# Eleven pairs of lead, five pairs of edge one-hots, rows added in threes, an earlier look-up: a two-layer graph kernel on one core

### What does this kernel compute?

```python
q, k, v = (feat @ W.T + b for each of q, k, v)            # 8 heads of 32
score = clip(einsum('ehd,ehd->eh', q[dst], k[src]) / sqrt(32), -10, 10)
alpha = exp(score - max) / segment_sum(exp(score - max), dst)
wv = segment_sum(alpha * v[src], dst)                     # pass one
x  = feat + wv @ Wp.T + bp
h  = layernorm(x) * g + b
x  = layernorm(feat + x + gelu(h @ W1.T + b1) @ W2.T + b2)
z  = x[src] @ Ws.T + x[dst] @ Wt.T                        # pass two
e  = where(z >= 0, z, 0.2 * z) @ Wattn.T
alpha = exp(e) / segment_sum(exp(e), src)[src]
agg = segment_sum(x[src] * alpha, dst)                    # pass three
out = layernorm(x + agg @ Wfc.T + bfc)
```

### Which lines change?

In pass one TensorE expands 11 pairs ahead of the sums instead of 9, and the edge one-hots have five places (three in `onehot`, two in `tr`) instead of three. In pass two VectorE adds three pairs' rows in a run, then attends to three pairs, where it took turns pair by pair before; the denominators' matmuls stand behind the last three pairs instead of the last five. In pass three TensorE's look-up stands after pair 7 instead of pair 9, and `low_onehots` stands between the two halves of `weighted` instead of behind them.

```diff
@@ -36,7 +36,7 @@
 PAIRS = G // 2
 SLOTS = S // 2
 FLIGHT = 5
-AHEAD = 9
+AHEAD = 11
 LEAD = 5
 RING = 3
 R = 2 * RING
@@ -197,6 +197,7 @@
         xs = msg[:].rearrange("p j c -> p (j c)")[:, 0:NB * C].rearrange("p (s c) -> p s c", s=NB)
         hn = sb("hn", [P, NB, C])
         tr = sb("tr", [P, NB, KC, P])
+        hot_pairs = [onehot[:, 2 * i:2 * i + 2, :] for i in range(RING)] + [tr[:, RING + i] for i in range(FLIGHT - RING)]
         xt = tr
         stats0 = prod[:, 2, 0:6 * NB].rearrange("p (s n) -> p s n", s=NB)
         mv0 = prod[:, 2, 6 * NB:8 * NB].rearrange("p (s n) -> p s n", s=NB)
@@ -498,7 +499,7 @@
         def target_rows(it):
             return wide[:, it % 2 * NB:(it % 2 + 1) * NB, 0:CW]
 
-        ZS = steps(["dots", "low", "masked", "kept", "added"])
+        ZS = steps([*(f"attended{p}" for p in range(PAIRS - 1)), "dots", "low", "masked", "kept", "added"])
         DS = steps(["ex", "part0", "left1", "part1", "left2", "part2"])
         feats = ring
         weights = room[:, 0:G * P].rearrange("p (j n) -> p j n", j=G)
@@ -965,8 +966,8 @@
                 if p == EARLY and earlier is not None:
                     pe.wait_ge(nd, earlier * ND + NDS["acc"])
                 into = pa if p < EARLY else px[:, FLIGHT]
-                for i, j in enumerate(flight(p)):
-                    mm = pe.matmul(into[:, 0:C + H], onehot[:, j, :], sums_in[:, 2 * (p % FLIGHT) + i, :], start=(p % EARLY == 0 and i == 0), stop=True,
+                for i in (0, 1):
+                    mm = pe.matmul(into[:, 0:C + H], hot_pairs[p % FLIGHT][:, i, :], sums_in[:, 2 * (p % FLIGHT) + i, :], start=(p % EARLY == 0 and i == 0), stop=True,
                                    skip_group_check=True)
                 mm.then_inc(summed, 1)
 
@@ -1115,8 +1116,9 @@
                         top_transposed()
                     if second and p == 4:
                         top_spread()
-                    if earlier is not None and p >= PAIRS - HALVES:
-                        denominators(earlier, p - (PAIRS - HALVES))
+                    if earlier is not None and p >= PAIRS - RING:
+                        for g in range(2 * (p - PAIRS + RING), min(2 * (p - PAIRS + RING) + 2, HALVES)):
+                            denominators(earlier, g)
 
             pe.wait_ge(t_ready, 1)
             pe.matmul(pn[:, 0:3 * W], zeros[:, 0:P], zeros[:, P:P + 3 * W], start=True, stop=True, skip_group_check=True)
@@ -1176,7 +1178,7 @@
                         agg_carried(v)
                     if earlier is not None and p == 6:
                         out_projected(earlier)
-                    if p == 9:
+                    if p == EARLY - 1:
                         look(v + 1)
 
             pe.wait_ge(ea, 1)
@@ -1216,6 +1218,7 @@
                 act.sem_inc(far[L], 1)
                 act.sem_inc(hot_t[L], 1)
             act.sem_inc(hot[0], RING)
+            act.wait_ge(xt_used, W)
 
             def node_distances(L, v, h):
 
@@ -1240,8 +1243,8 @@
             def edge_onehots(v, p):
 
                 act.wait_ge(far_e, v * PAIRS + p + 1)
-                act.wait_ge(summed, v * PAIRS + p + 1 + FLIGHT - RING)
-                act.activation(onehot[:, places(p), :], away[:, places(p), :], ACT.Relu, bias=1.0, scale=-1.0).then_inc(hot[0], 1)
+                act.wait_ge(summed, v * PAIRS + p + 1)
+                act.activation(hot_pairs[p % FLIGHT], away[:, places(p), :], ACT.Relu, bias=1.0, scale=-1.0).then_inc(hot[0], 1)
 
             def exps(v, p):
 
@@ -1774,13 +1777,14 @@
                     for i in (0, 1):
                         ins = dve.scalar_tensor_tensor(out=prod[:, p % 3, i * C:i * C + C], in0=zbuf[:, 2 * (p % FLIGHT) + i, 0:C], scalar=0.0, in1=attn_high,
                                                        op0=ALU.max, op1=ALU.mult, accum_out=dots[:, 0, 2 * p + i:2 * p + i + 1])
-                    if p == PAIRS - 1:
-                        ins.then_inc(zs, 1)
-
-                rows(0)
+                    ins.then_inc(zs, 1)
+
+                for p in range(RING):
+                    rows(p)
                 for p in range(PAIRS):
-                    if p + 1 < PAIRS:
-                        rows(p + 1)
+                    if p > PAIRS - RING:
+                        dve.wait_ge(zs, v * len(ZS) + ZS[f"attended{p - RING}"])
+                        dve.sem_inc(dve_seen, 1)
                     attend(p)
                     if second and p == 0:
                         dve.wait_ge(shift_pe, 1)
@@ -1791,6 +1795,12 @@
                     if earlier is not None:
                         for step in WEIGHED.get(p, []):
                             weighed(earlier, step)
+                    if p % RING == 0:
+                        for q in range(p + RING, min(p + 2 * RING, PAIRS)):
+                            if q >= FLIGHT:
+                                dve.wait_ge(zs, v * len(ZS) + ZS[f"attended{q - FLIGHT}"])
+                                dve.sem_inc(dve_seen, 1)
+                            rows(q)
 
                 def at(name):
                     return v * len(ZS) + ZS[name]
@@ -1986,8 +1996,8 @@
                 weighted(range(EARLY))
                 if earlier is not None:
                     late_added(earlier)
+                low_onehots(v + 1)
                 weighted(range(EARLY, PAIRS))
-                low_onehots(v + 1)
                 high_onehots(v + 1)
                 if earlier is not None:
                     output(earlier)
```

### What does the profiler show before the change?

How to read it: one execution, slowest core, us unless ns; L and a number is a source line. 1 busy time by engine, 2 the same in 40 slices (tenths; PEclk the granted TensorE clock), 3 DMA queues, 4 the chain that set the end, 5 groups by cost and what they waited for, 6 DMA issues and landing times.

```text
span 3056.2 us, 52711 instructions
## 1 busy us (share of the span) xinstructions
PE 2264.7 (74%) x9841; PEld 1717.7 (56%) x9842; DVE 2146.2 (70%) x6477; ACT 1175.1 (38%) x2751; POOL 1995.8 (65%) x1970
## 2 busy tenths in 40 slices
PE   6677787777877786999656666666655665989998
PEld 3455666655655565777434444444444444777776
DVE  5477777777777777222366766766666666999998
ACT  0266666666666664444322222222222210111111
POOL 0377777777777777500377777777777773666674
PEclk8799999999999998999877777777777776999999
DMA  5677777777777777111488888888888887888786
GB/s 189 208 228 233 232 233 228 234 230 224 228 232 232 231 229 210 59 44 63 140 254 257 259 258 256 258 257 259 257 258 256 257 259 233 269 279 276 260 275 215
DMA packets 358619, 691.82 MB, mean 226 GB/s; under 512 B 77381, under 2 KB 239935, under 8 KB 358570
## 3 DMA queue, kind: packets, MB, share of 16 engines
q0 software_dynamic: 134784, 425.63, 46.8%
q1 hardware_dynamic: 212122, 249.76, 25.9%
q10 hardware_dynamic: 11664, 15.87, 1.5%
HBM read 593.54 MB, written 97.52 MB: 226 GB/s over the span
## 4 chain that ended last, share of the span: by engine, by line
PE 31%; DMA 26%; DVE 18%; issue 14%; POOL 7%; DVEq 2%; ACT 1%; SPq 1%; POOLq 0%; ACTq 0%
PE ps_px L957 12%; DMA sb_w<-narrow_rows,sb_idx 7%; DMA sb_ring<-kv_rows,sb_idx 4%; DVE sb_room L1983 4%; DMA sb_ring<-proj_rows,sb_idx 3%; DMA sb_slots<-kv_rows,sb_idx 3%; PE ps_px L1049 3%; PE ps_pn L1098 3%; DMA sb_room<-kv_rows,sb_idx 3%; PE ps_px L1060 3%; DMA sb_xwm<-kv_rows,sb_idx 2%; POOL sb_ring L827 2%; PE ps_px L969 2%; PE ps_pa L969 2%; DVE sb_score L1572 2%
## 5 line engine op out<-in xcount | busy, mean ns | idle before, releaser
L957 PE MATMUL ps_px<-sb_room 128*128 x3240 | 985.6, 439 | 198.2 <-DVE sb_low_dots L1768 177.4
L957 PEld LDWEIGHTS ps_px<-sb_room 128*128 128x128 f32 x3240 | 676.7, 219 | 392.0 <-DVE sb_low_dots L1768 256.0
L827 POOL DMA_INDIRECT sb_ring<-proj_rows,sb_idx x324 | 311.8, 962 | 326.5 <-PE ps_px L957 239.1
L1225 ACT ACTIVATE sb_room<-sb_bits,sb_nn_tab 128x768 f32<-128x768 int16 x270 | 251.9, 933 | 636.5 <-PE ps_px L957 481.9
L827 POOL DMA_INDIRECT sb_ring<-kv_rows,sb_idx x324 | 327.1, 1010 | 195.0 <-issue 160.0
L827 POOL DMA_INDIRECT sb_w<-narrow_rows,sb_idx x324 | 319.0, 984 | 98.7 <-issue 75.8
L969 PE MATMUL ps_pa<-sb_wide,sb_onehot 128*128 128x264 f32 x864 | 256.0, 421 | 113.3 <-DVE sb_wide L1582 102.5
L1098 PE MATMUL ps_pn<-sb_room 128*128 128x75 bf16 x810 | 131.1, 311 | 229.1 <-DVE sb_room L1752 229.1
L969 PE MATMUL ps_px<-sb_wide,sb_onehot 128*128 128x264 f32 x756 | 213.0, 406 | 117.4 <-DVE sb_wide L1582 115.7
L1237 ACT ACTIVATE sb_bits<-sb_iota_w,sb_ndst_f 128x128 bf16<-128x128 f32 x810 | 276.7, 388 | 13.3 <-ACT sb_iota_w L1258 7.1
L1775 DVE SCALAR_TENSOR_TENSOR sb_prod<-sb_wide,ps_pa 128x256 f32<-128x256 f32 x750 | 280.1, 412 | 0.0
(11 more groups left out here) (283 smaller groups left out, 3993.8 us busy)
## 6 DMA issues: line engine op xcount, KB each, us to landing
sb_bits<-dst_short SPq DMA_DIRECT2D x280, 192.0 KB, 5.0
x_edges<-sb_ring SPq DMA_DIRECT2D x54, 768.0 KB, 4.4
sb_slots<-x_edges SPq DMA_DIRECT2D x54, 768.0 KB
x_edges<-sb_slots SPq DMA_DIRECT2D x27, 768.0 KB
sb_w<-x_edges SPq DMA_DIRECT2D x27, 768.0 KB, 5.1
sb_msg<-lo_rows SPq DMA_DIRECT2D x28, 576.0 KB, 6.9
kv_rows<-sb_slots ACTq DMA_DIRECT2D x25, 256.0 KB, 2.2
sb_ring<-kv_rows,sb_idx POOLq DMA_INDIRECT x324, 4.9
```

The costliest lines, as they stand in the source:

```text
L827: pool.indirect_dma_start(out=out[:, i, :], out_offset=None, in_=rows, in_offset=bass.IndirectOffsetOnAxis(ap=idx[:, 2 * p + i:2 * p + i + ...
L957: mm = pe.matmul(into, hots_t[:, 2 * p + i, :], flat(visit_rows[:, bass.ds(parity, 1), 0:width]), start=True, stop=True)
L1225: act.activation(hots_t[:, half(h), :], drow[:, h], ACT.Abs, bias=nn_tab[:, bass.ds(v, 1)]).then_inc(far[L], 1)
```

### How long did it take before?

| | before |
|---|---|
| time, median of 3 (us) | 3058.93 (3053.07 to 3064.71) |
| the profiled execution: its own time / its span (us) | 3057.97 / 3056.2 |
| busy: PE / VectorE / GpSimd / ScalarE (us) | 2264.7 / 2146.2 / 1995.8 / 1175.1 |
| granted TensorE clock, mean, share of full speed | 0.886 |
| pass one, roughly | 75 to 1210 us |
| node-wise layers between | 1210 to 1440 us |
| pass two, roughly | 1440 to 2540 us |
| pass three, roughly | 2560 to 3050 us |

### Did it help?

The kernel now needs 1.6% more time.

| | before | after |
|---|---|---|
| time, median of 10 runs each (us) | 3063.25 (3053.07 to 3074.13) | 3112.07 (3100.31 to 3125.68) |
| ratio to before, 95% interval | | 1.0155 (1.0131 to 1.0179) |
| span of the profiled execution (us) | 3056.2 | 3118.5 |
| last copy of pass one's early sums starts at (us) | 1199.4 | 1202.6 |
| last dots of pass two are added at (us) | 2531.7 | 2538.4 |

The change makes the kernel 49 us slower by the medians. In the two profiled executions the span grew by 62.3 us; that of the kernel after was one of its longer ones (3120.34 us by its own time). Of that 5.8 us lie ahead of pass three's first copy of `agg` (`agg` holds a visit's sums; its copy ends the visit), and 26 visits of pass three take (3108.1 - 2593.05) - (3046.0 - 2587.25) = 56.3 us more.

A forecast was written before the change was run, and what follows sets the result against it. The prediction took GpSimd's gather issue to bound passes one and two and VectorE to bound pass three. It summed 3059 + 35 (pass three) + 1 (end of pass two) = 3095 us, range 3072 to 3115 us.

The forecast's parts named there:

- the prediction's cause: Pass three: VectorE must wait for `low_rows`, since `low_onehots` moves ahead but their issue doesn't; 1.4 us more a visit.
- Passes one and two: GpSimd's issue of gathers, with a fixed 0.304 us gap, sets the pace; looser waits between other engines count 0.
- The 1 to 2 us: End of pass two: may grow by 1 to 2 us, as more pairs are attended to after the last gather lands.
- The look-up at pair 7: Pass three: the earlier look-up on TensorE gives nothing, because VectorE didn't wait for it.
- 35 us forecast for pass three: Pass three: 1.4 us more a visit over some 25 visits; 22 us with the shortest landing, 5.9 us.
- the landing: Pass three: `low_rows` take 5.9 to 7.8 us from issue to landing, 6.9 us in the median.
- the time to the issue: Pass three: `low_rows` are issued 17.86 us after VectorE's first weight, tied to the last pair's matmuls.
- the one visit that the forecast read: Pass three before the change: 17.44 us from one first weight to the next (2659.33 to 2676.77), paced by VectorE.
- one period, 18.8 us: Pass three: every visit takes T = 18.8 us, from T = 17.86 + 6.9 - T + 12.91; 1.4 us more than before.
- The way to the other side: Gathers shorten in passes one and two, and pass three's issue moves forward so the wait nearly vanishes; about 3050 us.

### Why was the prediction right?

**Main cause.** Forecast were 3095 us, 3072 to 3115; measured were 3112.07 us. The kernel got 49 us slower because VectorE, which sets the pace of pass three (busy 409.87 of 440 us there before), now waits for the rows that SyncE loads for the look-up. In the profiled executions its waits for them went from 3.8 us to 56.3 us, which is 52.5 of the 56.3 us that 26 visits of pass three took more. Moving `low_onehots`, the VectorE step that reads these rows, between the two halves of the weights, and nothing else, made the kernel 1.0176 times as long; the whole change with those rows issued earlier took 1.0008 times as long as before (0.9983 to 1.0033). This was the prediction's cause, and the runs show it.

**Passes one and two were counted at 0, and that held.** The argument was that GpSimd issues gathers without a pause other than a fixed 0.304 us, so that a looser coupling of the other engines can't help. In the profile after, the gap is the same 0.305 us. With those parts of the change alone the kernel took 3061.7 us against 3059.5 us. The 1 to 2 us that the end of pass two was to cost are too small for this comparison; its ratio of 1.0011 (0.9993 to 1.0029) neither shows nor excludes them.

**The look-up at pair 7 was counted at 0, and that held.** Alone it took 3057.99 us against 3059.5 us. None of VectorE's waits in the kernel before, from 2590 to 3046 us, is for the look-up, so nothing was to be won by it.

**The size was short: 35 us forecast for pass three, 56.3 us in the profiled execution.** The forecast was worked out for one visit that repeats, counted from VectorE's first weight (the first of the weighted one-hots it makes) to that of the next visit. From a first weight to the issue of the rows it put 17.86 us, then 6.9 us for the landing, then 12.91 us that VectorE still has to do; the sum, 37.67 us, is two visits, so one was to take 18.8 us. In the trace every second visit is long, with a wait, and the one behind it short. The 12 such couples of visits behind the first visit took 39.22 us each: 19.61 us to the issue, 6.64 us for the landing and 12.97 us behind it. So the mis-sized term is the time to the issue, 1.75 us more than forecast, while the landing was 0.26 us less.

Why the issue comes late can be followed. TensorE idles 3.6 to 5.9 us at the start of every short visit, and its first matmuls then run slowly: in one such visit the first 12 take 5.48 us, in the long visit ahead of it 2.85 us. In all 13 short visits together they take 64.8 us, 27.8 us more than at 2.85 us each. The delay goes through to the issue: in the 12 short visits that feed a wait, the time from the first weight to the issue is these 12 matmuls plus 14.6 to 15.0 us, whether they take 4.4 us (issue after 19.0 us) or 5.48 us (after 20.1 to 20.4 us).

The windows on these two kinds of start (length, then PE, PEld, DVE, ACT and POOL busy, then the granted clock, the share of TensorE's full clock):

```profile
2698.90:2704.00 5.10, 5.10 (x12) 4.11 (x13) 4.88 (x18) 0.00 (x0) 3.96 (x4) 0.50 0.87 289
2717.30:2720.00 2.70, 2.70 (x13) 2.39 (x14) 2.70 (x12) 0.00 (x0) 1.80 (x2) 1.00 0.58 159
```

The granted clock is 0.50 in the first, which is the level of 1.2 GHz, and 1.00 in the second, 2.4 GHz. The Trainium skill, TensorE: Matmul & The Clock Gate, section What's actually happening, says that the array has two clock states, 1.2 GHz when idle and 2.4 GHz when busy; the trace agrees, with 0.50 and 1.00. That the clock delays the issue is read from these rows. No run held the clock up with the wait in place, so it is argued and not shown by an experiment.

The 12 couples of visits make 18.6 us more than forecast for them. Another 7.1 us are the first visit, 25.98 us instead of 18.8, where VectorE waited 8.53 us for a load that took 9.8 us. Against that stands that the kernel before took 17.64 us a visit and not the 17.44 us of the one visit that the forecast read. The measured 3112.07 us lies 17 us above the forecast and only 3 us inside the stated range of 3072 to 3115 us. Neither the slow starts nor the first visit was in the working, so that the time still fell inside the range was in part luck.

**Long and short visits.** The prediction gave one period, 18.8 us. Its own working fixes only the sum of two neighbours, since a visit's wait depends on when the visit before had its last pair summed; the trace shows 21.09 and 18.41 us, and such couples throughout. By itself this would leave the sum of two visits as forecast, but in the short visits TensorE starts after an idle time of 3.6 to 5.9 us, and its first 12 matmuls take 4.38 to 5.48 us; in the long ones it starts after 0.8 us at most, and they take 2.75 to 2.85 us.

**The way to the other side** was that gathers get shorter in passes one and two, and that the issue of `low_rows`, SyncE's load of the look-up's rows, moves forward with the rest of SyncE's program. Neither came. A gather kept GpSimd busy 1.017 us in the stretch of pass one and 0.966 us in that of pass two before, 1.024 and 0.963 us after. And the issue couldn't move: the program puts it behind the stream that waits for the sums of the visit's last two tiles. Put ahead of that stream by hand it removed the wait, 3064.32 us against 3059.5 us.

### What carries over to other kernels?

Before work is moved forward on the engine that sets the pace, look for the load that feeds it: how long before its use it is issued, how long it takes to land, and whether its issue moves too. Here the rows had 7.71 us from issue to use, and took 6.9 us in the median to land; the change left them about 4 us. Moving the issue along took the loss away (1.0155 times the kernel before with the change, 1.0008 times with the earlier issue too). The Trainium skill, DMA: Bandwidth & Descriptors, section Rules for kernel authors, says to issue the DMA early and wait for it late; the change did the second half in reverse, and the run with the earlier issue bears the rule out.

Where one engine works with no gap but a fixed one, as GpSimd does in the stretches read here with 0.305 us between gathers, expect little of deeper leads and more buffers on the others. Here they brought nothing that could be measured: 3061.7 us against 3059.5 us.

### What did the hardware show beside that?

A late load on VectorE can slow TensorE too, since it lets TensorE go idle: after 5.10 us without work 12 matmuls took 5.48 us instead of 2.85 us, at a granted clock of 0.50. The length of the idle time alone does not tell which it will be. In the kernel before, they took 2.85 us after every idle time of 0.5 to 2.2 us at the same place, but 4.54 and 4.30 us after 2.38 and 2.57 us. In the kernel with `low_onehots` moved alone they took 2.85 us after 3.02 us, at a clock of 1.00, and 4.39 us after 2.03 us.

The 576 KB of `low_rows` take 5.4 to 7.8 us from issue to landing in all visits but one (6.7 in the median; 9.8 us in the first), with a 768 KB stream issued about 1 us ahead of them. The Trainium skill, DMA: Bandwidth & Descriptors, section Anatomy of one DMA, fits a DMA that GpSimd issues as 2.0 us and the bytes at 436 GB/s; an estimate by that page is 3.4 us for these 589,824 bytes alone and 5.2 us with the stream's 786,432 ahead of them. This load is issued by SyncE and shares the engines with gathers, and the trace has 6.7 us; the trace's figure decides.
